# Loading the own group of x by two transfers of 117 and 11 partitions instead of one of 128

### What does this kernel compute?

```python
h = jnp.maximum(_layernorm(x, axis=-1), 0.0)
adj_hat = adj + jnp.eye(adj.shape[0], dtype=adj.dtype)
d = 1.0 / jnp.sqrt(adj_hat.sum(axis=1))
norm_adj = d[:, None] * adj_hat * d[None, :]
return x + (norm_adj @ h) @ W.T + b
```

### What does the change do?

The transfer of `x_own` becomes two, of partitions 0 to 116 and 117 to 127. Each adds 16 to the same semaphore, and VectorE waits for 32 instead of 16. Nothing else is changed; the bytes are the same.

```diff
--- before.py
+++ after.py
@@ -40,6 +40,7 @@
 GROUP = OT
 GROUP_PAIRS = GROUP // 2
 X_SLOTS = 2
+LOW = 11
 
 
 RUNGS = list(range(1, 16)) + [8]
@@ -219,7 +220,8 @@
 
             def load_x(group):
                 if group * GROUP_PAIRS >= PAIRS:
-                    sp.dma_start(x_own[:, :, :], x_rows[group]).then_inc(x_own_in, 16)
+                    for first, behind in ((0, P - LOW), (P - LOW, P)):
+                        sp.dma_start(x_own[first:behind, :, :], x_rows[group, first:behind]).then_inc(x_own_in, 16)
                     return
                 if group >= X_SLOTS:
 
@@ -406,7 +408,7 @@
                 step = NORM_ORDER.index(pair)
                 x, i = x_of(pair)
                 if pair >= PAIRS:
-                    dve.wait_ge(x_own_in, 16)
+                    dve.wait_ge(x_own_in, 32)
                 else:
                     dve.wait_ge(x_in[group % X_SLOTS], 16 * (group // X_SLOTS + 1))
                 for k in range(2):
```

### What does the profiler show before the change?

How to read it: one execution, slowest core, us unless ns; L and a number is a source line. 1 busy time by engine, 2 the same in 40 slices (tenths; PEclk the granted TensorE clock), 3 DMA queues, 4 the chain that set the end, 5 groups by cost and what they waited for, 6 DMA issues and landing times.

```text
span 822.9 us, 3009 instructions; the slowest of 8 cores (820.7 to 822.9 us)
## 1 busy us (share of the span) xinstructions
PE 356.9 (43%) x618; PEld 154.0 (19%) x618; DVE 338.0 (41%) x478; ACT 259.0 (31%) x300; POOL 320.5 (39%) x403
## 2 busy tenths in 40 slices
PE   0343353334334323413644353425344343898646
PEld 0111121111111111101211121112111112343434
DVE  2434334342343343334434444334433445444546
ACT  1323223222233232223323333323332333533523
POOL 5543653642633274566641343144224322220000
PEclk9966666665756856668667776776757676799978
DMA  8999999999999999999999999999999999999994
GB/s 272 349 345 342 350 348 342 331 351 349 343 345 350 341 333 347 347 345 348 345 346 332 342 349 348 345 347 346 317 348 349 349 345 346 347 345 330 354 344 175
DMA packets 23316, 278.33 MB, mean 338 GB/s; under 512 B 2689, under 2 KB 3074, under 8 KB 3842
## 3 DMA queue, kind: packets, MB, share of 16 engines
q1 hardware_dynamic: 23042, 277.88, 98.3%
q10 hardware_dynamic: 256, 0.26, 0.1%
HBM read 277.09 MB, written 1.05 MB: 338 GB/s over the span
## 4 chain that ended last, share of the span: by engine, by line
DMA 87%; DVE 9%; POOL 2%; issue 1%; SPq 0%; PE 0%; POOLq 0%; DVEq 0%
DMA chunk<-adj_rows 87%; DVE parts L425 8%; POOL lane_sums L323 1%; POOL lane_sums L322 1%; DVE x_own L478 0%; POOL h_own L307 0%; SPq L249 0%; DVE stats L413 0%; POOL root L347 0%; POOL rstd L280 0%; PE banks L547 0%; POOLq L88 0%; DVE newton_row L432 0%; DVE meanvar L417 0%; SPq L239 0%
## 5 line engine op out<-in xcount | busy, mean ns | idle before, releaser
L488 PE MATMUL banks<-t_tiles,dh 128*128 128x512 f32 x416 | 296.1, 877 | 436.5 <-ACT dh L392 436.5
L425 DVE TENSOR_REDUCE parts<-chunk 128x1 f32<-128x2048 f32 (+2 forms) x115 | 256.3, 2229 | 379.0 <-DMA chunk<-adj_rows 378.9
L358 ACT ACTIVATE chunk<-chunk 128x2048 f32<-128x2048 f32 (+2 forms) x115 | 214.4, 1864 | 392.7 <-DMA chunk<-adj_rows 392.5
L488 PEld LDWEIGHTS banks<-t_tiles,dh 128*128 128x128 f32 x416 | 114.8, 290 | 615.9 <-issue 615.9
L347 POOL TENSOR_TENSOR root<-total,minus_half 128x1 f32<-128x1 f32 x56 | 31.0, 554 | 264.7 <-DVE total L471 264.3
L302 POOL TENSOR_SCALAR var_eps<-meanvar 128x2 f32<-128x2 f32 x32 | 7.3, 228 | 195.4 <-DVE meanvar L417 195.1
L392 ACT ACTIVATE dh<-x_ring,scale 128x256 f32<-128x256 f32 x52 | 26.4, 508 | 151.2 <-DVE scale L447 151.2
L323 POOL TENSOR_TENSOR lane_sums<-lane_sums,t_tiles 128x1024 f32<-128x1024 f32 x28 | 65.5, 2341 | 2.2
L322 POOL TENSOR_TENSOR lane_sums<-lane_sums,t_tiles 128x1024 f32<-128x1024 f32 x28 | 65.6, 2342 | 2.0 <-DMA t_tiles<-adj_cols 1.5
L307 POOL TENSOR_SCALAR x_ring<-x_ring,meanvar 128x256 f32<-128x256 f32 x56 | 63.7, 1146 | 2.9
L432 DVE TENSOR_SCALAR newton_row<-root,total 128x1 f32<-128x1 f32 x56 | 15.3, 273 | 85.9 <-POOL root L347 85.9
(11 more groups left out here) (47 smaller groups left out, 109.1 us busy)
## 6 DMA issues: line engine op xcount, KB each, us to landing
chunk<-adj_rows SPq DMA_DIRECT2D x111, 2048.0 KB, 25.9
t_tiles<-adj_cols SPq DMA_DIRECT2D x28, 1024.0 KB, 30.8
x_ring<-x_rows SPq DMA_DIRECT2D x7, 1024.0 KB, 25.9
t_own<-adj_cols SPq DMA_DIRECT2D x4, 1024.0 KB, 33.3
x_own<-x_rows SPq DMA_DIRECT2D x1, 1024.0 KB, 33.0
chunk<-adj_rows SPq DMA_DIRECT2D x1, 1024.0 KB, 18.7
out_rows<-x_own SPq DMA_DIRECT2D x3, 256.0 KB, 2.5
chunk<-adj_rows SPq DMA_DIRECT2D x1, 512.0 KB, 19.5
```

Source lines behind the costliest of these rows:

```text
L358: nc.scalar.activation(rows, rows, ACT.Copy, accum_out=part_of(tile, 2 * i + 1)).then_inc(act_summed, 1)
L425: nc.vector.tensor_reduce(part_of(tile, 2 * i), chunk_of(n)[:, 0:half], AX, ALU.add).then_inc(dve_summed, 1)
L488: last = nc.tensor.matmul(m_ps[:, IH * f + k, :], features[:, P * f:P * f + P], t_of(tile)[:, BANK * k:BANK * k + BANK], start=start, stop ...
```

### How fast was the old version?

| what | value |
|---|---|
| time, median of 3 | 824.47 us |
| profiled execution, its own time | 825.09 us |
| profiled execution, span of the slowest core | 822.9 us |
| spans of the eight cores | 820.7 to 822.9 us |
| busy share of PE / DVE / ACT / POOL | 43% / 41% / 31% / 39% |
| moved by DMA, mean rate | 278.33 MB, 338 GB/s |
| load of x_own | one transfer of 1024.0 KB |

### Did it help?

Change in run time: +0.35%.

The changed kernel takes 827.5 us, the median of 6 runs (827.37 to 828.29), beside 824.48 us (824.11 to 824.72) of the kernel before: 3.0 us more, a ratio of 1.0035 with a 95% interval of 1.0025 to 1.0045. The profiled execution took 827.95 us, and its slowest core 825.8 us.

The account below looks back on a forecast made before the run. The prediction took the transfers to bound the kernel, by the bytes each DMA engine is given. From 824.5 us, gain from relieved and loss from loaded late engines nearly cancelled to -0.2 us, giving 824.3 us, range 822.7 to 825.5 us.

Parts of the forecast that it names:

- The bound: Whole kernel: transfers bound it, 87% of the span waits for adjacency rows; engines always busy from 210 to 790 us.
- The second issue and completion cost nothing: At the x_own load: 0.43 us more on SyncE and a later landing cost nothing, as some 87 us are free.
- How the rows are dealt out: In the two x_own transfers: most engines probably get one or two 8 KB rows more, a few lose up to eight.
- The shift lives until the end: After x_own, engines never idle, so uneven shares last to the tail, where the mean engine idles 2.0 us.
- A row costs 0.38 us, and the rows that an engine had already cost nothing more: In the x_own load: an 8 KB row at 21.5 GB/s per engine; one or two more cost 0.4 to 0.8 us.
- Gain and loss nearly cancel, -0.2 us: At the kernel's end: 0 to -1.2 us if late engines are relieved, +0.4 to +0.8 us if loaded; likeliest -0.2 us.
- case of a loaded late engine: At the kernel's end: a late engine gets two more rows, the others' lead is wasted; 824.5 + 0.8 = 825.3 us.

### Why was the prediction wrong?

The prediction was 824.3 us, with 822.7 to 825.5 us as its range and a chance of 0.14 for slower by over 0.2%. The kernel took 827.5 us.

- *The bound: right.* It said that the transfers bound the kernel, with engines that never idle, so what counts is the work of each engine and not when this load lands. After the change the chain of waits is still 87% transfers, and the data, issued at 166 us, are read from 291 us on.
- *The second issue and completion cost nothing: right.* Two transfers that each cover all 128 partitions took 823.52 us beside 823.22 us, a ratio of 1.0006 (0.9997 to 1.0015).
- *How the rows are dealt out: right.* It expected one or two rows more on most engines and up to eight fewer on a few. The 24 completions behind the data show 13 engines with 9 rows and 11 engines with one more: 10 rows on the fullest, and for three engines none of the large transfer. It did not say how many rows follow from 117 and 11; the step holds as a range.
- *The shift lives until the end: right.* The changed kernel had moved 0.83 MB less than the kernel before at 240 us and 0.75 MB less at 800 us. The time between the first and the last completion of a chunk was 3.3 us before and 5.8 us after in 206 to 260 us, and 6.0 and 7.9 us in 700 to 800 us, where single cores scatter by several us.
- *A row costs 0.38 us, and the rows that an engine had already cost nothing more: wrong, and the first failed step.* Its sum took one or two rows more at the mean rate, 0.4 to 0.8 us. But the packets of this load slowed down, from 361 to 554 ns in the mean, as did the 16 KB packets beside them, from 782 to 1043 ns. That costs the eight rows that each engine had anyway 8 x 0.19 = 1.5 us, and makes each further row 0.55 us: 1.5 + 2 x 0.55 = 2.7 us in the place of 0.8 us. With 112 and 16 partitions, where every engine keeps 8 rows, the packets took 555 ns and the kernel 1.5 us more than before.
- *Gain and loss nearly cancel, -0.2 us: wrong, and the second failed step.* It let relieved engines give back up to 1.2 us. A chunk counts as landed only when the last of its 16 completions has come, and no gain from the three relieved engines, 3 us of work each, is seen: the kernel lost 3.0 us, beside 2.7 us from the fullest engines alone. Its case of a loaded late engine, 825.3 us, had that mechanism, but sized without the slow packets. Which engines were late before the change was not found out.

**The main cause.** One transfer of 128 partitions runs on all 16 DMA engines with 8 rows of 8 KB each. The transfers of 117 and 11 ran on 13 and 11 engines, the largest numbers up to 16 that divide them. The fullest took 10 packets of 554 ns, 5.5 us, where each took 8 of 361 ns, 2.9 us, before: 2.7 us more on the engines that every later chunk waits for, beside 3.0 us measured. Both parts are shown by a run: slow packets at an even share (partitions split 112 and 16) cost 1.5 us, and a more uneven share (119 and 9, seven engines with 18 rows) costs 7.6 us with packets of 609 ns, of which the slowdown of the eight rows at an even share would be 8 x (609 - 361) ns = 2.0 us. The sum has no term for the slowdown of the 16 KB packets beside the load (782 to 1043 ns); what that costs by itself was not separated.

What is not settled is why the packets slow down. They stay slow (576 ns) when the rows in HBM are padded by 256 B, the one padding that was tried. In a kernel with 32 rows loaded additionally they slow down from 389 to 502 ns when eight engines load neighbouring partitions instead of every fourth one. That points to where they write; but the rows read change along with the rows written, so the two sides were not separated. The Trainium skill, page "SBUF — State Buffer", section "Door 1: The DMA port swizzle", says that the 128 partitions share 16 ports, eight to a port, four neighbours at a time. The pair of kernels with 32 more rows agrees in direction, and no run here shows a port itself.

### What carries over to other kernels?

Where transfers bound a kernel, cut a load so that every piece still covers all 128 partitions (along the free dimension), and not by partitions: the split in half rows cost nothing that could be measured, 112 and 16 cost 1.5 us, 117 and 11 cost 3.0 us, and 119 and 9 cost 7.6 us. Before cutting by partitions, find the divisors of each piece, multiply the rows of the fullest engine by a disturbed packet time, and set the product against the even share. This was measured on one load of 1 MB in a kernel whose DMA engines never idle. The cost is paid even if nobody waits for the load itself, since what is queued behind it on the same engines comes later.

### What was not expected of the hardware?

- 128 packets of 8 KB took 361 ns in the mean in one transfer of 128 partitions, with 77% of them under 330 ns, and 554 ns in transfers of 117 and 11, with 9% under 330 ns. Even shares do not cure that: 555 ns with 112 and 16.
- The DMA share was 1.00 both before and after in 160 to 210 us, while the rate fell from 346 to 331 GB/s (from 190 to 206 us, from 347 to 291 GB/s). The busy share does not tell a working engine from one whose packets are held up; the rate beside it does.
- A deficit of bytes came back in part and was lost again: 0.95 MB at 202 us, 0.44 MB at 210 us, 0.83 MB at 240 us. Why it came back for a few microseconds is not shown; the time stayed lost.
- 32 additional packets of 8 KB cost as much at 389 ns as at 502 ns (+1.9 and +1.6 us for the two kernels). With four rows on an engine the difference would be 0.45 us, less than these times resolve, while the slowdown of all 128 packets at an even share cost a measurable 1.5 us.
- With 119 and 9 partitions, two of the sixteen completions came from 193.5 to 197.2 us and the other fourteen from 202.4 to 208.5 us, on every core: the engines of the small transfer include those of the large one, so the fullest carry 18 rows while seven carry none.
